# Attention outputs of the loop: copied from PSUM by ScalarE and normalised by GpSimd, instead of both steps on VectorE

**Profiler page.** How to read it: one execution, slowest core, us unless ns; L and a number is a source line. 1 busy time by engine, 2 the same in 40 slices (tenths; PEclk the granted TensorE clock), 3 DMA queues, 4 the chain that set the end, 5 groups by cost and what they waited for, 6 DMA issues and landing times.

```text
span 306.3 us, 7067 instructions
## 1 busy us (share of the span) xinstructions
PE 287.1 (94%) x2763; PEld 150.6 (49%) x2763; DVE 241.9 (79%) x539; ACT 194.5 (63%) x373; POOL 86.0 (28%) x137
## 2 busy tenths in 40 slices
PE   8889998989999999999989999999998899996794
PEld 3456754533433434434434434434446766575583
DVE  3575787789899999899899899895306699688973
ACT  1386434978888898898888898889682321331401
POOL 4125111019677131051561961013000101303110
PEclk9799999999999999999999999999999999999999
DMA  7786973811201110220110110100000000000001
GB/s 246 176 283 191 351 241 109 264 47 56 54 5 52 56 35 22 55 54 3 53 55 3 55 54 6 52 4 0 3 0 2 0 3 0 1 0 2 0 16 55
DMA packets 17949, 20.41 MB, mean 67 GB/s; under 512 B 1942, under 2 KB 16858, under 8 KB 17502
## 3 DMA queue, kind: packets, MB, share of 16 engines
q1 hardware_dynamic: 17916, 19.96, 21.9%
HBM read 10.84 MB, written 6.82 MB: 58 GB/s over the span
## 4 chain that ended last, share of the span: by engine, by line
PE 70%; DVE 12%; ACT 8%; SPq 4%; issue 3%; DMA 2%; POOL 1%; POOLq 0%; DVEq 0%; ACTq 0%
PE ps L1132 20%; PE ps L1085 14%; PE ps L1108 6%; PE ps L1036 5%; ACT parts L522 4%; PE ps L1145 3%; PE ps L1094 3%; SPq L263 2%; PE ps L1117 2%; PE ps L1288 2%; PE ps L985 2%; PE ps L1223 2%; PE ps L1019 2%; DMA stk<-mrow 2%; DVE kv L632 2%
## 5 line engine op out<-in xcount | busy, mean ns | idle before, releaser
L694 DVE TENSOR_REDUCE mneg<-ps 128x1 f32<-128x512 f32 x256 | 159.8, 680 | 19.5 <-PE ps L1094 16.8
L522 ACT ACTIVATE parts<-ps 128x512 f32<-128x512 f32 x256 | 137.5, 592 | 27.5 <-PE ps L1117 15.0
L1108 PE MATMUL ps<-stk 63*128 63x512 bf16 x256 | 87.3, 384 | 1.2 <-ACT kv L502 0.7
L1085 PE MATMUL ps<-stk 60*128 60x512 bf16 x256 | 83.8, 383 | 3.3 <-DMA stk<-mrow 1.3
L1132 PE MATMUL ps<-parts,vb 128*32 128x256 f32 x1024 | 81.0, 391 | 0.2 <-ACT oev L513 0.2
L1085 PEld LDWEIGHTS ps<-stk 60*128 60x128 bf16 x256 | 21.1, 93 | 57.2 <-issue 27.1
L1117 PE MATMUL ps<-cb 64*128 64x128 bf16 x256 | 33.5, 216 | 0.0
L1094 PE MATMUL ps<-cb 64*128 64x128 bf16 x256 | 32.1, 216 | 0.0
L342 POOL CAST mprt<-mneg 128x16 bf16<-128x16 f32 x16 | 3.4, 212 | 102.0 <-DVE mneg L694 80.9
L1132 PEld LDWEIGHTS ps<-parts,vb 128*32 128x32 f32 x1024 | 20.6, 108 | 21.8 <-issue 9.7
L1108 PEld LDWEIGHTS ps<-stk 63*128 63x128 bf16 x256 | 22.4, 93 | 8.9 <-ACT parts L522 4.9
(11 more groups left out here) (155 smaller groups left out, 362.9 us busy)
## 6 DMA issues: line engine op xcount, KB each, us to landing
kv<-kv SPq DMA_DIRECT2D x2, 896.0 KB
stk<-qk_gk SPq DMA_DIRECT2D x16, 96.0 KB, 2.3
stk<-qk_gq SPq DMA_DIRECT2D x16, 96.0 KB, 2.3
stk<-qk_sk SPq DMA_DIRECT2D x16, 96.0 KB, 2.3
stk<-qk_sq SPq DMA_DIRECT2D x16, 96.0 KB, 2.3
stk<-mrow SPq DMA_DIRECT2D x64, 3.0 KB
wc<-pk_c SPq DMA_DIRECT2D x1, 1024.0 KB, 6.0
qk_gk<-parts SPq DMA_DIRECT2D x2, 384.0 KB, 3.7
```

The costliest lines, as they stand in the source:

```text
L522: act.activation(a_buf[:, (4 * n + kt) % A_BUFS, h, :], bank(st_bank(n, kt, pos)), ACT.Exp) \
L694: dve.tensor_reduce(mneg[:, step % 2, r:r + 1], bank(s_bank(step, r)), AX.X, ALU.max, negate=True) \
L1085: ins = pe.matmul(dst, stk[at:at + MROW, u, 1, pair, P * q:P * (q + 1)], stk[at:at + MROW, u, 0, pair, :], start=True, stop=u % 2 == 1)
L1108: ins = pe.matmul(bank(st_bank(step, kt, pos)), stk[at:at + MROW + PARTS, u, 0, pair, P * kt:P * (kt + 1)], stk[at:at + MROW + PARTS, u, 1 ...
```

**Starting point.**

| what | before |
|---|---|
| median time | 307.79 us |
| profiled execution, its time and its span | 308.09 us, 306.3 us |
| busy: PE, DVE, ACT, POOL | 287.1, 241.9, 194.5, 86.0 us |
| one reduction to row maxima, L694 | 680 ns, x256 |
| one exponential of 128x512, L522 | 592 ns, x256 |
| one reciprocal of the sums, L701, on DVE | 248 ns (14 in 80 to 230 us) |
| one normalisation, L709, on DVE | 277 ns (14 in 80 to 230 us) |
| one copy of `oev`, L513, on ACT | 613 ns, x17 |

**Task.**

```python
def _mha(x, wq, wk, wv, wo, bias):                 # B=2 batches here, S=512, 16 heads of 8
    scores = jnp.einsum('bqhd,bkhd->bhqk', q, k) / np.sqrt(dh) + bias
    a = jax.nn.softmax(scores, axis=-1)
    o = jnp.einsum('bhqk,bkhd->bqhd', a, v).reshape(b, s, dm)
    return o @ wo
...
o1 = _mha(nx, grid_wq, ..., gb); o2 = _mha(nx, reg_wq, ..., rb)
o3 = _mha(nx, ent_wq, ..., eb);  o4 = _mha(nx, sem_wq, ..., sb)
gate = softmax(concat([o1, o2, o3, o4]) @ fus_wg + fus_bg)
fused = (gate[0] * o1 + gate[1] * o2 + gate[2] * o3 + gate[3] * o4) @ fus_wo
```

**Patch.** VectorE no longer touches the transposed outputs inside the loop. ScalarE copies their 16 groups of nine columns from bank 7 to a new buffer `obk`, after the 13th exponential of the step; GpSimd raises the 16 sums to the power -1 and multiplies, ahead of `split(n + 2)`. TensorE's waits for a free bank 7 (`o_back` in the last step, `max_t`) now follow the copy; the wait of the first output product for the normalised outputs of the last step stays as it is. The last normalisation, behind the loop, stays on VectorE.

```diff
@@ GpSimd
+            def o_norm(n, ty, slot):
+                o4 = obk[:, :, :].rearrange("p (q h) c -> p q h c", h=G)
+                gp.wait_ge(sm["o_copied"], n + 1)
+                dst = o_sb[:, ty, :, slot, :].rearrange("p q (h d) -> p q h d", d=DH)
+                link(gp.tensor_tensor(orp[:, :].unsqueeze(2), obk[:, :, DH:DH + 1], mone[:, :].unsqueeze(2), ALU.pow))
+                inv = orp[:, :].rearrange("p (q h) -> p q h", h=G).unsqueeze(3).broadcast_to([P, QT, G, DH])
+                gp.tensor_tensor(dst, o4[:, :, :, 0:DH], inv, ALU.mult).then_inc(sm["o_norm"], 1)
             for n in range(STEPS - 2):
+                o_norm(n, (n + 1) % 2, (n + 1) // 2)
                 split(n + 2)
...
+            for n in range(STEPS - 2, STEPS):
+                o_norm(n, (n + 1) % 2, (n + 1) // 2)
@@ ScalarE
+            def o_copy_back(n):
+                act.wait_ge(sm["ot_ready"], n + 2)
+                if n > 0:
+                    act.wait_ge(sm["o_norm"], n)
+                act.activation(obk[:, :, :], bank(7).rearrange("p (n c) -> p n c", c=VW)[:, :, 0:DH + 1], ACT.Copy) \
+                    .then_inc(sm["o_copied"], 1)
...
+                        if kt == 3 and pos == 0:
+                            o_copy_back(n)
@@ VectorE, behind the loop and in it
-                dve.wait_ge(sm["o_rec"], n + 1)
+                dve.wait_ge(sm["o_rec"], 1)
+                dve.wait_ge(sm["o_norm"], n)
...
-                    if r == 10:
-                        o_inv(n)
-                    if r == 11:
-                        o_norm(n, (n + 1) % 2, (n + 1) // 2)
@@ TensorE, o_back of the last step
-                    pe.wait_ge(sm["o_norm"], n)
+                    pe.wait_ge(sm["o_copied"], n)
@@ TensorE, max_t
-                    pe.wait_ge(sm["o_norm"], step - 1)
+                    pe.wait_ge(sm["o_copied"], step - 1)
```

More of the change, by code:

```diff
@@ L87, in program @@
         orec = sb("orec", [P, QT * G])
+        obk = sb("obk", [P, QT * G, DH + 1])
+        orp = sb("orp", [P, QT * G])
+        mone = sb("mone", [P, QT * G])
         mv = sb("mv", [P, 4, NT, 2])
@@ L180, in program @@
           nx_ready nxs_ready qk_mm part1 resid1 part2 part3 tok_mm tok_act ones_set
-          primed s_ready s_max split_step m_split mt_ready mt_evac st_ready st_free a_free o_evac ot_ready o_norm o_rec
+          primed s_ready s_max split_step m_split mt_ready mt_evac st_ready st_free a_free o_evac ot_ready o_copied o_norm o_rec
           loc_scores loc_max loc_soft loc_exp loc_sum loc_inv loc_out
@@ L300, in _ @@
             link = chainer(gp, sm["gp_chain"])
-            link(gp.memset(mhalf[:, :], -0.5))
+            gp.memset(mhalf[:, :], -0.5)
+            link(gp.memset(mone[:, :], -1.0))
             def inv_std(k, eps, t0, t1, var, ready):
```

**Estimate beforehand.** The loop's chain of waits was taken as TensorE's with a few pieces of ScalarE. From 307.8 us, minus 1 for relief, plus 6.5 for stalls and 3 for the end, gives 316.3 us, range 308.5 to 319.5.

**After the run.** The kernel now needs 3.2% more time.

The changed kernel takes 316.97 us (median of four runs, 316.46 to 318.63) against 307.87 us for the kernel before (median of four runs), so 9.1 us slower by the medians. The ratio of all runs on record is 1.0322, 95% interval 1.0286 to 1.0358, which is 8.8 to 11.0 us; it isn't the quotient of the two medians, which is 1.0296. The profiled execution of after took 316.46 us, with a span of 314.7 us.

What follows compares the result with a forecast made beforehand.

Steps and rivals of the forecast that it cites:

- Main cause: On GpSimd, the power grows with the columns: sixteen cost an estimated 3.5 us, copy to multiply about 3.9 us.
- Relief of VectorE: In the loop, VectorE loses 0.5 us a step but holds 2.1% of the chain of waits: 1 us gained.
- ScalarE's copy: In the loop, the copy falls where ScalarE has gaps: nothing counted for it.
- Stalls in the loop: Four steps' splits come 2.2, 3.0, 2.4 and 1.9 us late; TensorE stalls for most of these 9.5 us.
- give-back: In the loop, stretches in which ScalarE was the limit give back perhaps 3 us of the stalls.
- The end: Behind the loop, the first output product waits for the normalised outputs until about 231.5: 3 us more, all on the path.
- The way to the other side: On GpSimd, power mostly a fixed cost, sixteen columns under 1.3 us, kernel 307.0 us; that cost form given a third.

**Why the prediction was right.**

The prediction was 316.3 us, and 316.97 us was measured. The direction and the cause were right. The terms of the sum were less exact than their total, which is so near by luck.

- Main cause. The kernel is slower because GpSimd's reciprocal by a power takes 2.91 us for the 16 sums, where VectorE needed 0.25 us. With the power cut to 4 columns (1.01 us), and copies, multiplications and waits left as they are, the kernel ran level with the one before (ratio 1.0008) instead of 3.2% slower. The prediction had worked out 3.5 us from the one row of a power before, 1037 ns for 4 columns, taking all but 0.22 us of it as growing with the columns; 0.38 us is fixed and each column costs 158 ns.
- Relief of VectorE. It was said to be worth little, 1 us over the loop, because VectorE's row maxima held 2.1% of the chain of waits. With the power cut short the loop took 166.05 us against 166.80, so 0.75 us, near enough. Taking about 0.5 us a step from an engine that was 79% busy was worth nearly nothing, since TensorE set the pace.
- ScalarE's copy was counted as free, in gaps. It takes 290 ns a step, and the loop with the short power, which held all copies, was still shorter than before: right.
- Stalls in the loop. It was said that the normalisation doesn't fit beside the local work of four steps, that the splits come 2.2, 3.0, 2.4 and 1.9 us late, and that 6.5 us remain after some give-back. Spreading the same local work over more steps took the loop from 171.25 to 166.56 us, so the mechanism is shown. The size was about 5.2 us (171.25 against 166.05 with the power cut to 4 columns). The single figures were off: TensorE stood for 1.10, 1.82 and 1.14 us, 4.06 in all, and the third split cost it next to nothing. Most of the remaining 1.1 us is a lower clock behind the longest of these stalls, which the prediction didn't have. Where three full steps follow one another, a late engine doesn't fall late anew in each: GpSimd's own short waits for TensorE vanish, and the lateness is that of one long run of work, from the split at 65.45 to that at 102.43 us (36.98 us against 32.45 before, so 4.5 more and not 7.6). No run showed the give-back from stretches limited by ScalarE that the prediction had taken off, and this account does without it.
- The end. The wait of the first output product for the last normalised outputs was put at 3 us, and it was 3.05. Left out was what follows: TensorE's granted clock fell to 0.5 in the wait, and the work behind it took 2.7 us longer. With 14 matmuls of constants in the wait, the clock stayed at 1.0 and those 2.7 us were gone. The end cost 5.75 us, and with the last normalisation alone given back to VectorE it cost nothing. This is the term that was mis-sized most.
- What the wait at the end was for. The prediction took it as a wait for data. By the kernel's code it is one for a free bank: the first output product multiplies outputs that were transposed a step earlier, and it waits because it also writes PSUM bank 7, which VectorE's normalisation used to read. After the change the last to read bank 7 is ScalarE's copy. That ended at 230.42 us; TensorE ran out of work at 231.07 and stood until 234.04. Two other waits for bank 7 were moved to the copy, this one wasn't. The last step's outputs are first read by the transposes for the second batch, which in the kernel before started 8.3 us behind the first output product (236.66 against 228.34 us). So the 5.75 us look avoidable with the normalisation left on GpSimd, by moving this wait too. No run tried it: this is argued from the code and the timeline, and not shown.
- The sum. Loop and end together were forecast at 8.5 us: 5.5 for the loop, stalls less relief, where 4.45 were measured, and 3 for the end, where it was 5.75. Together they came to 10.2 us in the profiled executions, of which 1.8 was hidden by a quicker start of the kernel; in the medians the difference is 9.1 us. Errors of opposite sign and the start make the total closer than the terms deserve.
- The way to the other side was a power whose cost is mostly fixed. It isn't: 0.38 us of 1.01 at four columns. What such a cheap power would give was nearly seen with the four columns: 307.32 us against 307.15, a draw and not a gain.

**What to carry to other kernels.**

A busy share says nothing on relief: look first whether the engine is in the chain of waits, and where the work goes, whether its duration grows with the size, from any row of that operation. An engine that is idle 70% of the time can still be full in a few steps, so lay the new work into each step's gap and not into the average; where it doesn't fit, move the other work of that engine to emptier steps. And look at the last pass separately: work that has a whole step to hide in the loop may have nothing to hide behind at the end, and a wait of TensorE there cost nearly twice its length here, as its clock fell. When the reader of a buffer changes, go through every wait that guards this buffer and ask whether it is for the data or for the space; a wait for space belongs on the new reader.

**What the runs showed of the hardware.**

- A power on GpSimd took 1.01 us for 128x4 and 2.91 us for 128x16 float32 values: 158 ns for each further column, where an addition took 2.3 ns.
- Standing still for 3.0 us cost TensorE another 2.7 us at half clock. One of the three stalls in the loop, 1.82 us long, was followed by a lower clock too, while the split of the maxima was awaited; the stretches there:

```profile
90.00:92.00 2.00, 0.18 (x6) 0.11 (x3) 0.78 (x2) 0.93 (x2) 1.70 (x7) 1.00 0.33 92
92.00:94.00 2.00, 2.00 (x20) 0.57 (x18) 1.37 (x3) 1.69 (x4) 2.00 (x2) 0.78 0.34 105
94.00:96.00 2.00, 2.00 (x13) 0.32 (x11) 1.21 (x2) 0.93 (x2) 1.92 (x2) 0.50 0.04 13
96.00:98.00 2.00, 2.00 (x20) 1.01 (x18) 1.38 (x2) 1.49 (x3) 1.92 (x2) 0.87 0.01 2
```

  The step with this stall lost 2.7 us (13.58 us between transposes, against 10.85 with the short power), 0.9 more than the wait. It took 13.82 us with the last step given back to VectorE, and 13.83 with the last wait filled, so this repeats. The stalls of 1.10 and 1.14 us cost 1.3 and 0.95 us. What a stall costs beyond itself also changed between kernels: with the local work spread, the same wait of 3.0 us at the end was followed by 1.5 us of loss and not 2.7 (84.3 us to the end, against 85.5), the first eight products still at 1.24 us and the next at 2.13:

```profile
229.23 1.24 PE L1251 MATMUL ps<-wop,kv 128*128 128x132 f32 x8 [2.97 <-POOL o_sb L436]
...
230.94 2.13 PE L1251 MATMUL ps<-wop,kv 128*128 128x132 f32 x8
```

- The start of the kernel, ahead of anything that the change touches, took between 57.8 and 61.5 us in the profiled executions. The longest went with a granted clock of 0.66 from 10 to 20 us, 59.75 us with 0.83, and 57.95 us with 1.00. The clock in this stretch isn't all of it, as 60.84 us went with 0.83 and 59.06 us with 1.00 too.
